# Attention-only iterations with key sums by TensorE, and an expert stage with its norms in PSUM

### What is the reference?

```python
def _L0_ffn_ref(x, ...):                      # x is (8, 1024, 256)
    q, k, v = jnp.split(x @ in_proj_w.T + in_proj_b, 3, axis=-1)      # 16 heads of 16
    attn = jax.nn.softmax(jnp.einsum('tbhd,sbhd->bhts', q, k) * scale, axis=-1)
    ctx = jnp.einsum('bhts,sbhd->tbhd', attn, v).reshape(T, B, C)
    h = _layernorm(x + ctx @ out_w.T + out_b, ln1_g, ln1_b)
    assign = jnp.max(top_k(softmax(flat @ router_w.T + router_b), 2).index, axis=-1)
    oe = gelu(flat @ w1[e].T + b1[e]) @ w2[e].T + b2[e]               # e = assign
    return _layernorm(h + moe_out, ln2_g, ln2_b)
x = x + _layernorm(_L0_ffn_ref(_layernorm(x), ...))
```

### Which lines change?

In iterations from 33 on, each engine runs a body of its own (`drain`). There the weighted values go into `late`, the memory of the finished `state`, and PE sums them over the 8 keys: for each row group and half of the channels, 8 matmuls against the identity accumulate `late[..., s]`, transposed, in PSUM; 32 per iteration. VectorE's sums and `cx` are gone there, its next products wait for its own earlier sums only, and it does the multiplication of the softmax by the reciprocal, which was GpSimd's. The store of `h` is put one iteration later in SyncE's order, for all iterations. In the expert stage ScalarE writes both normalized tiles to PSUM (`n1_p`, `n2_p`, one buffer each where SBUF had two), so that VectorE's scale, offset and final addition read PSUM; the transposes move to `pW` and `pV`, one buffer each; ScalarE's first norm goes to the end of its iteration; VectorE adds the epsilon that GpSimd added; and the second half of the last pair, which holds no rows, is neither fetched nor sent. The diff, cut to its core:

```diff
+        late = state[:, :, :].rearrange("p w d -> p (w d)").rearrange("p (r c s) -> p r c s", r=2, s=ROWS)
...
-        sum_b, n1_b, hb_b, n2_b = (s2, x0), (s1, x1), (h, x1r), (xn, xb)
+        sum_b, hb_b = (s2, x0), (h, x1r)
...
+        n1_p, n2_p = (pZ[:, n, :].rearrange("p (r d) -> p r d", r=2) for n in range(2))
...
+        def drained(p, stage=B2):
+
+            return p.first - stage + B2 >= A2 + UNITS
+
         def weighted(engine, p, r):
 
-            engine.tensor_tensor(weigh[:, r, :, :].rearrange("p (h d) s -> p h d s", d=AD),
+            into = late if drained(p) else weigh
+            engine.tensor_tensor(into[:, r, :, :].rearrange("p (h d) s -> p h d s", d=AD),
...
-                if p.runs(B3):
-                    sp.wait_ge(hb_ok, p.now(B3))
-                    sp.dma_start(x_unit(h_v, p.unit(B3)), h[:]).then_inc(h_out, 16)
+                if p.runs(B4):
+                    sp.wait_ge(hb_ok, p.now(B4))
+                    sp.dma_start(x_unit(h_v, p.unit(B4)), h[:]).then_inc(h_out, 16)
...
+            def summed(p):
+
+                out = pY[:, 0, :].rearrange("p (c r t) -> p c r t", c=2, r=2)
+                if not drained(p, B3):
+                    pe.wait_ge(cx_ok, p.now(B3, 2))
+                    transposes(out, cx, KC).then_inc(cxT_ps, 1)
+                    return
+                for r in (1, 0):
+                    pe.wait_ge(pv_ok[r], p.now(B3))
+                    for c in range(KC):
+                        for s in range(ROWS):
+                            mm = nc.tensor.matmul(out[:, c, r, :], late[:, r, c * P:(c + 1) * P, s], ident[:], start=(s == 0), stop=(s == ROWS - 1),
+                                                  skip_group_check=True)
+                mm.then_inc(cxT_ps, 1)
...
-                    if j >= 2:
-                        pe.wait_ge(gT_sb, j - 1)
-                    transposes(pZ[:, j % 2, :].rearrange("p (c r t) -> p c r t", c=2, r=2), g_b[j % 2], KC).then_inc(gT_ps, 1)
+                    if j >= 1:
+                        pe.wait_ge(gT_sb, j)
+                    transposes(pVt, g_b[j % 2], KC).then_inc(gT_ps, 1)
...
-                    if j >= 2:
-                        act.wait_ge(sum_ok, j - 1)
-                    norm_rows(n2_b[j % 2], hb_b[j % 2], nm_m[:, past, 1, :], rs_m[:, past, 1, :]).then_inc(n2_ok, 1)
+                    if j >= 1:
+                        act.wait_ge(sum_ok, j)
+                    norm_rows(n2_p, hb_b[j % 2], nm_m[:, past, 1, :], rs_m[:, past, 1, :]).then_inc(n2_ok, 1)
...
+                j = it - M4
+                if 0 <= j < TILE_PAIRS:
+                    act.wait_ge(nm_ok, it - 2 - M3 + 1)
+                    if j >= 1:
+                        act.wait_ge(hb2_ok, j)
+                    norm_rows(n1_p, sum_b[j % 2], nm_m[:, past, 0, :], rs_m[:, past, 0, :]).then_inc(n1_ok, 1)
...
-                dve.wait_ge(cx_ok, p.prev(B2, 2))
+                if p.first > A2 + UNITS:
+                    dve.wait_ge(sc_ok, p.prev(B2, 2))
+                else:
+                    dve.wait_ge(cx_ok, p.prev(B2, 2))
...
+            def drain(p):
...
+                if p.runs(B2):
+                    scores(p)
...
+                if p.runs(B2):
+                    total(p)
+                    dve.wait_ge(rden_ok, p.now(B2))
+                    v.tensor_tensor(pr[:], pr[:], rden[:].unsqueeze(3).to_broadcast([P, 2, AH, ROWS]), ALU.mult).then_inc(pr_ok, 1)
+                    dve.wait_ge(v_sb, p.prev(B1, 2))
+                    dve.wait_ge(cxT_ps, p.now(B3))
+                    dve.wait_ge(pr_ok, p.now(B2))
+                    weighted(v, p, 1)
...
+                if p.runs(B3):
+                    second_sum(p)
+                if p.runs(B4):
+                    routes(p)
...
-                    v.tensor_tensor(out_b[j % 2], n2_b[j % 2][:], slots[j % SLOTS][:, :, DM:2 * DM], ALU.add).then_inc(sum_ok, 1)
+                    v.tensor_tensor(out_b[j % 2], n2_p, slots[j % SLOTS][:, :, DM:2 * DM], ALU.add).then_inc(sum_ok, 1)
...
+                    v.tensor_tensor(n1_p, n1_p, ln2_g[:].unsqueeze(1).to_broadcast([P, 2, DM]), ALU.mult).then_inc(l2g_ok, 1)
...
+                    v.tensor_tensor(hb_b[j % 2][:], n1_p, ln2_b[:].unsqueeze(1).to_broadcast([P, 2, DM]), ALU.add).then_inc(hb2_ok, 1)
...
+                    v.tensor_scalar(var_m[:, it % 4, lo:hi, :], mv_m[:, it % 4, lo:hi, :, 1], EPS, None, ALU.add).then_inc(var_ok, 1)
...
-                g.tensor_tensor(var_m[:, it % 4, lo:hi, :], mv_m[:, it % 4, lo:hi, :, 1], eps[:, 0:2 * (hi - lo)].rearrange("p (a r) -> p a r", r=2),
-                                ALU.add).then_inc(var_ok, 1)
...
-                if it < TILE_PAIRS:
+                if it < TILE_PAIRS - 1:
                     fetch(it, 1)
```

More of the change, by code:

```diff
@@ new lines, in drain @@
+            def drain(p):
+                if p.runs(B3):
+                    bank_free(pe, p, (qkv_sb, p.prev(B1, 2, -1)), (exp_ok, p.prev(A2, 2)), (xbT_sb, p.prev(B1)), (cxT_sb, p.prev(B3)))
+                    summed(p)
+                if p.runs(A3):
+                    pe.wait_ge(y_ok, p.now(A3))
+                    bank_free(pe, p, (h_ok, p.prev(A2, 2)), (ysum_ok, p.prev(A2, 2)), (s2_ok, p.prev(B3)), (s1_ok, p.prev(A3)))
+                    transposes(yT_v, y, XB).then_inc(yT_ps, 1)
+                    pe.wait_ge(yT_sb, p.now(A3))
+                    for r in range(2):
+                        mm = project(pZ[:, 0, r * DM:(r + 1) * DM], lambda k: yT[:, k, r, :], w_out, XB, 0, DM)
+                    mm.then_inc(out_ps, 1)
+                if p.runs(B1):
+                    pe.wait_ge(xb_ok, p.now(B1))
+                    bank_free(pe, p, (cxT_sb, p.now(B3)), (qkv_sb, p.prev(B1, 2)), (v_sb, p.prev(B1, 2)), (xbT_sb, p.prev(B1)))
+                    transposes(pY[:, 0, :].rearrange("p (c r t) -> p c r t", c=2, r=2), xb, KC).then_inc(xbT_ps, 1)
+                    pe.wait_ge(xbT_sb, p.now(B1))
+                    for r, bank in enumerate((pY, pX)):
+                        project(bank[:, 0, :], lambda k: xbT[:, k, r, :], w_qkv, KC, 0, 2 * DM)
+                        project(bank[:, 1, 0:DM], lambda k: xbT[:, k, r, :], w_qkv, KC, 2 * DM, DM).then_inc(qkv_ps, 1)
+                if p.runs(B3):
+                    pe.wait_ge(cxT_sb, p.now(B3))
+                    bank_free(pe, p, (yT_sb, p.now(A3)), (h_ok, p.prev(A2, 2)), (s2_ok, p.prev(B3)))
+                    attended()
+                if p.runs(B4):
+                    pe.wait_ge(hb_ok, p.now(B4))
+                    bank_free(pe, p, (cbT_sb, p.prev(A1)), (lg_sb, p.prev(B4)))
+                    transposes(pWt, h, KC).then_inc(hT_ps, 1)
+                    pe.wait_ge(hT_sb, p.now(B4))
+                    routes()
@@ new lines, in attended @@
+            def attended():
+                nc.tensor.matmul(pZ[:, 1, :], rows_of_part[:, 0:1].to_broadcast([P, P]), o_b3[:].unsqueeze(1).to_broadcast([P, 2, DM]),
+                                 start=True, stop=False, skip_group_check=True)
+                for r in range(2):
+                    for k in range(KC):
+                        mm = nc.tensor.matmul(pZ[:, 1, r * DM:(r + 1) * DM], cxT[:, k, r, :], w_o[:, k, :], start=False, stop=(k == KC - 1),
+                                              skip_group_check=True)
+                mm.then_inc(ao_ps, 1)
@@ L525, in body, with routes @@
+            def routes():
+                for r in range(2):
+                    mm = project(pW[:, r * EXP:(r + 1) * EXP], lambda k: hT[:, k, r, :], w_r, KC, 0, EXP)
+                mm.then_inc(lg_ps, 1)
             def body(p):
+                if drained(p):
+                    drain(p)
+                    return
                 if p.first == A2:
@@ L539, in body @@
                 if p.runs(B3):
-                    pe.wait_ge(cx_ok, p.now(B3, 2))
                     bank_free(pe, p, (qkv_sb, p.prev(B1, 2, -1)), (exp_ok, p.prev(A2, 2)), (xbT_sb, p.prev(B1)), (cxT_sb, p.prev(B3)))
-                    transposes(pY[:, 0, :].rearrange("p (c r t) -> p c r t", c=2, r=2), cx, KC).then_inc(cxT_ps, 1)
+                    summed(p)
                 if p.runs(B4):
@@ L566, in body @@
                     pe.wait_ge(hT_sb, p.now(B4))
-                    for r in range(2):
-                        mm = project(pW[:, r * EXP:(r + 1) * EXP], lambda k: hT[:, k, r, :], w_r, KC, 0, EXP)
-                    mm.then_inc(lg_ps, 1)
+                    routes()
                 if p.runs(A2):
@@ L716, in _ @@
                 if 0 <= j < TILE_PAIRS:
-                    pe.wait_ge(rows_in[j % SLOTS], 32 * (j // SLOTS + 1))
-                    if j >= 2:
-                        pe.wait_ge(rT_sb, j - 1)
-                    transposes(pWt if j % 2 == 0 else pVt, slots[j % SLOTS], KC).then_inc(rT_ps, 1)
+                    pe.wait_ge(rows_in[j % SLOTS], 32 * (j // SLOTS + 1) - (16 if j == TILE_PAIRS - 1 else 0))
+                    if j >= 1:
+                        pe.wait_ge(rT_sb, j)
```

(219 more changed lines are left out.)

18 lines of the change are left out of this document (4 added, 14 removed).

### Where does the old version spend its time?

How to read it: one execution, slowest core, us unless ns; L and a number is a source line. 1 busy time by engine, 2 the same in 40 slices (tenths; PEclk the granted TensorE clock), 3 DMA queues, 4 the chain that set the end, 5 groups by cost and what they waited for, 6 DMA issues and landing times.

```text
span 1823.9 us, 29957 instructions
## 1 busy us (share of the span) xinstructions
PE 1505.6 (83%) x8149; PEld 1174.9 (64%) x8150; DVE 1354.6 (74%) x2416; ACT 995.3 (55%) x2116; POOL 1353.0 (74%) x1433
## 2 busy tenths in 40 slices
PE   2899999999999999999999999999853324887771
PEld 1677667777777777777777777777632213665550
DVE  2333448888888888888888888888898855566664
ACT  2465656666666666666666666666421111454542
POOL 3354448888888888888888888888754515588886
PEclk9899999999999999999999999999975556999996
DMA  3000100000011100000111000001100022233331
GB/s 106 13 18 18 35 18 24 30 30 29 29 35 42 39 29 29 29 29 29 35 45 36 29 29 29 29 29 35 41 18 23 23 110 64 80 104 107 111 99 39
DMA packets 55866, 78.43 MB, mean 43 GB/s; under 512 B 6541, under 2 KB 48192, under 8 KB 55424
## 3 DMA queue, kind: packets, MB, share of 16 engines
q1 hardware_dynamic: 46496, 50.17, 8.4%
q0 software_dynamic: 9312, 27.54, 5.0%
HBM read 52.26 MB, written 26.48 MB: 43 GB/s over the span
## 4 chain that ended last, share of the span: by engine, by line
PE 54%; DVE 20%; issue 9%; POOL 8%; ACT 5%; DMA 2%; DVEq 1%; SPq 0%; POOLq 0%; ACTq 0%
PE pX L492 7%; PE pZ L492 6%; PE pX L619 6%; PE pY L507 6%; DVE pX L1020 5%; PE pY L492 4%; DVE cx L986 4%; PE pW L612 3%; PE pZ L518 3%; PE pZ L592 2%; PE pY L483 2%; POOL spread L410 2%; PE pZ L516 2%; POOL out L1460 2%; DVE spread L972 2%
## 5 line engine op out<-in xcount | busy, mean ns | idle before, releaser
L410 POOL TENSOR_TENSOR spread<-qkv,pr 128x2048 f32<-128x2048 f32 x58 | 274.4, 4732 | 11.8 <-POOL pr L1400 10.9
L418 DVE TENSOR_TENSOR em<-em,bc 128x1024 f32<-128x1024 f32 x32 | 130.6, 4080 | 80.2 <-ACT em L741 80.2
L741 ACT ACTIVATE em<-pY,ncum 128x128 f32<-128x128 f32 x512 | 138.4, 380 | 60.9 <-PE pY L507 60.9
L1020 DVE SCALAR_TENSOR_TENSOR pX<-xs,conv_w,pX 128x256 f32<-128x256 f32 x384 | 159.0, 481 | 15.9 <-ACT pX L849 14.7
L972 DVE TENSOR_TENSOR spread<-qkv 128x2048 f32 (+1 forms) x64 | 151.2, 2363 | 10.0 <-issue 7.9
L979 DVE TENSOR_REDUCE sc<-spread 128x128 f32<-128x2048 f32 x64 | 146.4, 2288 | 2.2
L986 DVE TENSOR_REDUCE cx<-spread 128x256 f32<-128x2048 f32 x64 | 145.7, 2277 | 2.7 <-POOL spread L410 2.5
L518 PE MATMUL pZ<-dtx,em 128*128 128x64 f32 x1024 | 144.2, 264 | 0.0
L507 PEld LDWEIGHTS pY<-upto,da 128*128 128x128 f32 x1024 | 135.6, 192 | 5.0 <-issue 0.3
L518 PEld LDWEIGHTS pZ<-dtx,em 128*128 128x128 f32 x1024 | 136.7, 195 | 0.0
L507 PE MATMUL pY<-upto,da 128*128 128x128 f32 x1024 | 135.9, 276 | 0.0
(11 more groups left out here) (319 smaller groups left out, 4195.9 us busy)
## 6 DMA issues: line engine op xcount, KB each, us to landing
xa<-in_x SPq DMA_DIRECT2D x32, 256.0 KB, 2.8
xr<-in_x SPq DMA_DIRECT2D x32, 256.0 KB, 3.2
rows_d<-x SPq DMA_DIRECT2D x32, 256.0 KB, 2.2
x1r<-rows_d SPq DMA_DIRECT2D x32, 256.0 KB, 3.1
rows_d<-h SPq DMA_DIRECT2D x32, 256.0 KB, 2.2
qkv<-in_w SPq DMA_DIRECT2D x2, 2048.0 KB, 10.4
w_in<-in_w_in SPq DMA_DIRECT2D x1, 1288.0 KB, 5.4
out<-y,idx POOLq DMA_INDIRECT x72, 2.6
```

What stands on the lines that cost most here:

```text
L410: engine.tensor_tensor(weigh[:, r, :, :].rearrange("p (h d) s -> p h d s", d=AD), vals[:, ring_of(p.unit(B2)), :, :].rearrange("p o (h d) ...
L418: engine.tensor_tensor(em[:, r, :, :], em[:, r, :, :], bc[:, r, :].unsqueeze(1).to_broadcast([P, NH, P]), ALU.mult).then_inc(m_ok[r], 1)
L741: ins = nc.scalar.activation(em[:, r, hd, :], pY[:, hd // 4, (hd % 4) * P:(hd % 4 + 1) * P], ACT.Exp, bias=ncum[:, r, hd:hd + 1])
L1020: ins = v.scalar_tensor_tensor(xT_v[:, b, :, :], xs[:, b, :, k:k + P], conv_w[:, b, k:k + 1], xT_v[:, b, :, :], ALU.mult, ALU.add)
```

### How long did it take before?

| what | value |
|---|---|
| median of 3 runs | 1822.25 us (1821.96 to 1822.31) |
| the profiled execution, its span | 1825.67 us, 1823.9 us |
| PE, DVE, ACT, POOL busy over the span | 83%, 74%, 55%, 74% |
| 1380 to 1420 us (attention-only): PE, DVE, POOL busy | 10.18, 35.45, 25.57 of 40 us |
| 1640 to 1700 us (experts): PE, DVE, ACT, POOL busy | 46.45, 37.91, 28.51, 50.10 of 60 us |
| chain of waits: products of one attention-only iteration start at | 1344.63, 1368.35, 1391.11, 1413.92, 1436.72 us |
| chain of waits: first logits operation of the routing after the last one | 1480.63 us |

### Faster or slower?

The edit saved 1.1% of the run time.

The changed kernel takes 1802.71 us (median of 4 runs, 1801.62 to 1804.24) against 1822.28 us before: a ratio of 0.9887 (95% interval 0.9875 to 0.9900), or 19.6 us less. In the profiled executions the 21.4 us between the spans (1823.9 and 1802.5 us) fall as follows. A full iteration is one that still runs the state-space stages. The marks are records of the trace: the end of GpSimd's product `y` in the last full iteration, the first operation of the routing, the first gather of the expert stage, the start of PE's last matmul.

A forecast was written before the change was run, and what follows sets the result against it. The prediction took a VectorE-GpSimd ring to bound the attention-only iterations, PE the main loop and GpSimd's order the experts. Savings of 30, 3 and 10 us sum to 43 us, giving 1779 us, between 1758 and 1801 us 8 times in 10.

The forecast's parts named there:

- the attention part: Attention-only iterations: about 30 us saved over six iterations, plus 3 us behind the last one.
- The ring opens: Attention-only iterations: VectorE and GpSimd stop waiting for each other in a 22.8 us ring; GpSimd's 6.45 us weighting runs alongside.
- PE sums an iteration in 9 us: Attention-only iterations: PE's 32 summing matmuls at 0.28 us each take about 9 us.
- PE and VectorE nearly tie at 17 to 18 us: Attention-only iterations: PE's chain about 17 us, VectorE's work about 15 plus some 2 us; 17 to 18 us an iteration.
- the price of 3.4 us: Attention-only iterations: PE's output projection, 13.6 us over four iterations, was counted at 3.4 us each.
- Six equal iterations, and 3 us behind them: Attention-only iterations: six save about 30 us; behind the last, a key sum leaves and matmuls enter, saving 3 us.
- The later store of `h` is off the main loop's path: Main loop: PE sets its time, so it should not move; the later store of `h` costs nothing there.
- GpSimd sets the pace of the experts: Expert stage: if GpSimd's order sets the pace, losing the epsilon saves 11 to 16 us over 36 pairs; 10 us counted.
- The give-back through the single buffers: Expert stage: single buffers tie ScalarE's second norm to VectorE's final addition and the output store, returning some of 11 to 16 us.
- The strongest way to the other side: Attention-only iterations: strided loads make each summing matmul cost 0.60 us, PE's chain 27 us; without expert gain, 1848 us.

### Why was the prediction wrong?

The forecast was 1779 us, 43 us less: 30 from the attention-only iterations, 3 behind the last of them, 10 from the experts. Measured were 19.6 us. The main cause of what was measured is the expert stage: put alone into the kernel before, it took 1805.42 us against 1822.13, 16.7 of the 19.6 us. Of the forecast's terms the attention part is the one that failed: it was to bring 33 us and brings 2.7, which is not clear of noise.

- **The ring opens: right.** VectorE's next products no longer wait for GpSimd's weighting, and the 22.8 us ring of the two engines is gone from the chain.
- **PE sums an iteration in 9 us: wrong, 15.4.** This is the failing step. The price, 0.28 us a matmul, was taken from a transpose, whose weights lie side by side and which is one record; the summing matmul is two records of 0.24 us, and each loads weights of which the elements lie 32 bytes apart. A load took 336 ns, dense ones 190. With one line changed, so that the weights lie side by side, the sums took 9.0 us on average and the kernel 1793.62 us. That this is the forecast's number is luck: the transposes of the price ran at a granted clock of 0.50 to 0.59, and at 1.00 four of them take 0.45 us, 0.11 each, where a dense summing matmul takes 0.23 (7.4 us for 32 at 1.00). The Trainium skill's page "SBUF — State Buffer" (section "Door 1: The DMA port swizzle") says that SBUF is read in lines of 16 bytes and that each step to a new line costs; the two layouts agree with that in direction, and no run steps the stride. By the Trainium skill's page "TensorE: Matmul & The Clock Gate" (section "LDWEIGHTS (loading the stationary operand)") a load takes its number of columns over 1.2, in ns, an estimate of 107 for these 128; here loads of 128 columns took 190 ns dense and 336 strided, so the measurement decides.
- **PE and VectorE nearly tie at 17 to 18 us: wrong.** PE ran at 20.4 us with the strided loads. The rest of its chain was forecast too dear, 8 us (17 less 9) where it took 5.0 (20.4 less 15.4): the projection's eight records took 1.7 us at a granted clock of 1.00, where the price of 3.4 us was read at 0.50 to 0.59; PE, now at work nearly throughout, had 0.91 on average. With dense loads VectorE set 19.8 us: its first product runs into GpSimd's weighting and takes 4.0 us instead of 2.3, and writing the dense layout cost it 1.4 us. So even with dense loads the routing started only 12.0 us earlier than before (1468.6 against 1480.6 us), where the forecast had 33.
- **Six equal iterations, and 3 us behind them: wrong.** An attention-only iteration begins with VectorE's first product. The four steps from one such start to the next went from 23.7, 22.8, 22.8 and 22.8 us to 26.1, 21.9, 20.4 and 20.4; in the first of them PE still has projections beside the sums. The way from the end of GpSimd's last product of the state-space layer (`y`) to the first of these products fell from 26.1 to 21.5 us, and the way from the last of them to the routing grew from 43.9 to 47.5, where the forecast had 3 us less. Together that is about the 4.2 us that the traces show for this stretch; what each cause is worth alone was not run.
- **The later store of `h` is off the main loop's path: right there but for one iteration, and left out of the rest.** In the iterations that still run the state-space layer the period is 40.4 us with either order. In the last of them GpSimd waits 2.4 us for the store, and `y`, which then meets VectorE's product, takes 4.4 us instead of 2.4. In the attention-only iterations, for which the forecast counted nothing, the later store is what keeps them from growing: with the store put back alone the kernel took 1811.55 us, 8.8 us more, and 6.1 us more than with the expert stage alone and the old attention.
- **GpSimd sets the pace of the experts: right in part; 10 us forecast, 16.7 measured.** In the kernel before, GpSimd had the largest part of the stage's chain of waits, about 53 of 140 us, but in a ring with VectorE (34 us) and the output store (20 us). The change relieves GpSimd twice, by the epsilon, which the forecast priced, and by the norms in PSUM, for which it counted nothing. With the norms back in SBUF or the epsilon back on GpSimd the time stays at 1800.9 and 1802.0 us; with both it is 1814.67, and the chain is almost GpSimd alone. So either one is enough, and what takes over is PE's chain at 6.4 us a pair. The give-back through the single buffers did not come: over 120 us in the middle of the stage ScalarE waits only 8.8 us for VectorE's final addition, and VectorE's waits for the store, 29.5 us before, are gone. The rest of the stage's gain, about 5 us (16.7 less 12.0), belongs to the new orders, the single buffers or the half pair left out; no run tells them apart.
- **The strongest way to the other side** named the strided load, at 0.60 us a matmul; it cost 0.48, and the expert stage hid that in the total.

### What carries over to other kernels?

When work moves to PE, price it by a row with the same operand layout and the same kind of instruction: a transpose of dense tiles says little about a matmul whose weights are strided. When two changes each relieve the engine that sets the pace, try each alone, since the next limit may make one of them redundant: here either relief of GpSimd was enough. Before moving a store in an in-order queue, look at which load stands behind it: here the place of one store was worth 8.8 us, and without it the rewritten attention would have cost 6.1.

### What did the runs show of the hardware?

In the attention-only iterations GpSimd and VectorE held each other up when both read two SBUF tiles. Two timelines of the changed kernel show it (start us, length us, engine, line, operation), GpSimd's and VectorE's:

```profile
1406.36 6.53 POOL L417 TENSOR_TENSOR state<-qkv,pr 128x2048 f32<-128x2048 f32 x1
1412.85 2.24 POOL L1508 TENSOR_TENSOR var_f<-mv_f,eps 128x2 f32<-128x2 f32 x1
```

```profile
1406.19 2.29 DVE L417 TENSOR_TENSOR state<-qkv,pr 128x2048 f32<-128x2048 f32 x1 [0.25 <-DVE pr L1208]
...
1411.01 4.03 DVE L1103 TENSOR_TENSOR spread<-qkv 128x2048 f32 x1 [0.78 <-issue]
...
1417.28 2.28 DVE L1103 TENSOR_TENSOR spread<-qkv 128x2048 f32 x1
```

GpSimd's weighting takes 6.53 us behind VectorE's (4.5 us in the full iterations); VectorE's product, started 1.9 us before that weighting ends, takes 4.03 instead of 2.28 us; and GpSimd's next operation on two elements, 0.19 us elsewhere, ends with it after 2.24 us. By these rows they took turns rather than shared. The Trainium skill's page "SBUF — State Buffer" (section "Who interferes with whom") says that a VectorE instruction with two SBUF inputs contends with a GpSimd instruction that reads SBUF; these rows agree. Work that is moved to run beside the other engine's is therefore not free, even where no semaphore ties the two.
